# A convolution stage whose output statistics are taken behind each pair of mixed rows, with two scale requests a batch and its normalisations spread over the batch end and steps 0 to 5

## The chip, the cores and the metric

The kernel runs on one core of a Trainium2 chip. The metric is the device time of one execution in microseconds (us), as the median of several runs. The engines are TensorE (PE in the profile, PEld for its weight loads), VectorE (DVE), ScalarE (ACT), GpSimd (POOL) and SyncE (SP), which issues the transfers. Each engine works through its own queue in order; semaphores tie the queues together.

## The reference

The program is four residual blocks in a row over x of shape (8, 1024, 256): differential attention, a ternary feed-forward layer, a gated depthwise convolution, and a mixture of experts. The change touches the third:

```python
x = x + layernorm(conv_block(layernorm(x)))

def conv_block(inputs, W1, b1, W2, b2, conv_shared_weight):   # B, T, D = 8, 1024, 256; H, K = 16, 15
    h = einsum('btd,de->bte', inputs, W1) + b1                # 256 -> 512
    a, g = split(h, 2, axis=-1)
    x = a * sigmoid(g)
    filt = softmax(conv_shared_weight)                        # one 15-tap filter for each of 16 heads
    conv = depthwise_conv(x, filt, padding='SAME')            # along t
    return einsum('btd,de->bte', conv, W2) + b2
```

`layernorm` subtracts the mean and divides by the square root of the variance plus 1e-5, over the 256 features of a row.

## The kernel before

The program is one launch, written as queues for each engine. `convolve` (from L1478) is the convolution stage; the feed-forward stage ahead of it and the experts stage behind it are interleaved with its first and last batches. It goes through the eight batches of 1024 rows in a software pipeline. In turn `b` of the main loop (`rest` of each engine, b from -1 to 8) four things run side by side:

- the gates of batch b+1: 9 steps (`CNT` = 9, n = 0 to 8), each of a window of 128 rows. TensorE forms 512 columns in seven matmuls (`gates`, L1582 and L1585), ScalarE takes the sigmoid (`sigmoid`, L1688), VectorE multiplies (`gated`, L1795). The gates use two PSUM banks, so the gates of step n wait for the product of step n-2.
- the filters of batch b, steps 0 to 5: TensorE multiplies by band matrices (`filtered`, L1598), ScalarE copies out (`copy_filtered`, L1696), TensorE turns the result (`turn_c`, L1608, from step 3 on), ScalarE copies that (`copy_turned`, L1705). Behind step 8 TensorE mixes the features (`mixed`, L1616) of 8 tiles of 128 rows (`SB` = 8), in two lots of four tiles with the last two turns of `turn_x` between them; VectorE adds the bias to each pair of tiles (`add_bias`, L1801) into `yb`.
- the input of batch b+2: VectorE takes statistics (`in_stats`, L1765, at steps 2 and 3) and, in `spread`, the means and variances (L1776, L1778); GpSimd raises variance plus eps to the power -0.5 (`Power.serve`, L1001); VectorE forms the product of mean and scale (`scales`, L1782). ScalarE normalises four tiles at step 5 and two each at steps 6 and 7 (`norm_x`, L1665), TensorE turns them (`turn_x`, L1572: half 0 at steps 6 and 7, half 1 at the batch end), ScalarE rounds (`round_x`, L1681), VectorE keeps the rest (`rest_x`, L1788).
- the output of batch b-1: VectorE takes the statistics of its 8 tiles at steps 0 and 1 (`out_stats`, L1771), `spread` at step 1, `scales` at step 3; ScalarE normalises four tiles at step 4 and four at step 5 (`norm_out`, also L1665, tile `cnv_yb`), and VectorE adds them to x at steps 6 and 7 (`finish`, L1807). SyncE stores the batch, then loads batch b+3 into the same buffer.

GpSimd answers the scale requests in the order of the list `requests`: one for the output and one for the input in each turn. In the program's order of GpSimd, all but the last of them stand ahead of two requests of the experts stage (`moe_first`) and the last one behind. Turn 7 has no gates to compute, and `after` runs parts of the experts stage in turns 7 and 8: in turn 8, step 1, the experts' group scores on VectorE, and at step 3 the first SiLU on ScalarE (L2313) and the first product with it on VectorE (L2465).

The order of ScalarE around the change, within a step, is:

```python
if b >= 1 and n in (4, 5):
    norm_out(b - 1, n - 4)
if b + 2 < B and n == 5:
    norm_x(b + 2, 0, 0, GT)
if b + 2 < B and n in (6, 7):
    round_x(b + 2, 0, n - 6)
    norm_x(b + 2, 1, (n - 6) * GT // 2, (n - 5) * GT // 2)
```

Of the kernel before, what the change touches and what calls it, by code (L numbers as in the profile page):

```python
# [22 lines left out]
GT = 4  # L23
# [1323 lines left out]
def project_attend_ffn_conv_experts(nc, I, C, parts, values, heads, x_in, x_mid, x_conv, x_out):  # L1347
# [4 lines left out]
    with ExitStack() as ctx:  # L1352
# [56 lines left out]
        def _(pool):  # L1409
# [11 lines left out]
            cnv.gpsimd(pool, B, 2 * B - 1)  # L1421
            moe_first, moe_rest = moe.gpsimd(pool)
            moe_first()
            cnv.gpsimd(pool, 2 * B - 1, 2 * B)
# [53 lines left out]
def convolve(nc, ctx, I, C, x_in, x_out, low, merge_ends, banks, merged, rows_stored):  # L1478
# [33 lines left out]
    for b in range(-2, B + 1):  # L1512
        requests += [("out", b - 1)] * (b >= 1) + [("in", b + 2)] * (b + 2 < B)
# [41 lines left out]
    def gpsimd(pool, first, end):  # L1555
        for k, (kind, b) in enumerate(requests):
            if first <= k < end:
                n = ("in", "out").index(kind)
                power.serve(nc, pool, var[:, n], rstd[:, n], k)
# [103 lines left out]
    def scalar(act):  # L1663
# [43 lines left out]
        def norm_out(b, h):  # L1707
            act.wait_ge(out_scale, b + 1)
            for t in range(h * GT, (h + 1) * GT):
                ins = scaled(yb[:, t], yb[:, t], 1, t)  # L1710
            ins.then_inc(yn_ready, 1)
# [15 lines left out]
        def rest(ffn_out, after):  # L1727
            for b in range(-1, B + 1):
                for n in range(CNT):
# [8 lines left out]
                    if b >= 1 and n in (4, 5):  # L1738
                        norm_out(b - 1, n - 4)
                    if b + 2 < B and n == 5:  # L1740
                        norm_x(b + 2, 0, 0, GT)
# [9 lines left out]
                if b + 2 < B:  # L1751
                    for c in range(EC):
                        round_x(b + 2, 1, c)

        return ffn_part, rest

    def vector(v):
# [9 lines left out]
        def out_stats(b, h):  # L1767
            if h == 0:
                v.wait_ge(yo_read, (b + 1) * (SB // 2))
            for t in range(h * GT, (h + 1) * GT):  # L1770
                out_chain.mark(v.bn_stats(stats[:, 1, t, :], yb[:, t]))  # L1771

        def spread(n, chain):
            chain.wait()
            for t in range(SB):
                chain.mark(v.bn_aggr(mv[:, n, t, :], stats[:, n, t, :]))  # L1776
            chain.wait()
            power.request(v.tensor_scalar(var[:, n], mv[:, n, :, 1], EPS, None, ALU.add))  # L1778

        def scales(n, k, ready):  # L1780
            power.receive(v, k)
            v.scalar_tensor_tensor(out=nmr[:, n], in0=mv[:, n, :, 0], scalar=-1.0, in1=rstd[:, n], op0=ALU.mult, op1=ALU.mult).then_inc(ready, 1)  # L1782
# [27 lines left out]
        def ffn_part(g, n):  # L1810
# [10 lines left out]
            if g == G - 2 and n == FM - 1:  # L1821
# [12 lines left out]
                scales(0, asked["in", 0], in_scale)  # L1834
# [5 lines left out]
        def rest(ffn_stats, ffn_scales, ffn_finish, after):  # L1840
            for b in range(-1, B + 1):
                for n in range(CNT):
# [8 lines left out]
                    if b >= 1 and n < 2:  # L1851
                        out_stats(b - 1, n)
                        if n == 1:
                            spread(1, out_chain)
                    if b + 2 < B and n in (2, 3):
                        in_stats(b + 2, n - 2)
                        if n == 3:
# [850 lines left out]
```

## Time and profile before

| | |
|---|---|
| median of 3 runs (lowest to highest) | 3365.51 us (3363.77 to 3369.1) |
| span of the profiled execution, first to last instruction | 3355.1 us |
| median time less that span, what lies around the instructions | 10.4 us |
| TensorE busy | 3168.1 us (94%) |
| VectorE busy | 2670.6 us (80%) |
| ScalarE busy | 2308.5 us (69%) |
| GpSimd busy | 1764.4 us (53%) |
| mean granted TensorE clock, as a share of full speed | 0.978 |
| the convolution's main loop, turns 0 to 8 | from 2502.9 to 2771.5 us of the span |

The profile has one execution; its own time is known as its span alone. Busy shares are averages over all stages, most of the span being attention. The stage of this change is about 270 us of 3355, so it must be read in its own window, where the ends of the waits tell which engine the others stand behind.

### The profile page before, as it was taken

How to read it: one execution, taken by the hardware profiler on the slowest of the kernel's cores; microseconds unless marked ns; L12 is line 12 of the kernel's file. 1: busy time of each engine (PE TensorE's matmuls, PEld its weight loads, DVE VectorE, ACT ScalarE, POOL GpSimd, SP SyncE). 2: the span in 40 equal slices, each digit the busy share in tenths (PEclk: the TensorE clock that was granted, in tenths of full speed). 3: DMA queues.
4: the chain of work that ended last, by engine and by line, in shares of the span. 5: the costliest groups of instructions: out<-in, count | busy, mean ns of one | idle time of the engine just before them, and what ended most of it. 6: DMA issues, size and time to landing. Idle time of an engine off the chain costs nothing.

```text
span 3355.1 us, 114037 instructions
## 1 busy us (share of the span) xinstructions
PE 3168.1 (94%) x45502; PEld 2167.5 (65%) x45502; DVE 2670.6 (80%) x6068; ACT 2308.5 (69%) x4989; POOL 1764.4 (53%) x3173
## 2 busy tenths in 40 slices
PE   8999899999999999999999998999989989969987
PEld 6776455565555555555555555888877776648863
DVE  7887899999999999999999992666665548856657
ACT  5665588788778878887888886677665456635533
POOL 1441377777777777777777775111110115646652
PEclk9999899999999999999999999999999999989999
DMA  7788533333333333333333313222144115446658
GB/s 235 237 276 262 91 87 86 86 80 85 82 84 86 85 80 84 87 86 85 80 83 84 86 45 101 76 87 84 51 124 123 59 57 160 123 137 189 197 174 323
DMA packets 381497, 396.59 MB, mean 118 GB/s; under 512 B 121704, under 2 KB 294760, under 8 KB 378920
## 3 DMA queue, kind: packets, MB, share of 16 engines
q1 hardware_dynamic: 366088, 349.32, 37.7%
q0 software_dynamic: 13728, 37.83, 3.1%
q8 instruction: 362, 5.93, 0.8%
q10 hardware_dynamic: 1152, 2.14, 0.2%
q14 instruction: 167, 1.37, 0.2%
HBM read 230.29 MB, written 157.25 MB: 116 GB/s over the span
## 4 chain that ended last, share of the span: by engine, by line
PE 69%; POOL 8%; DVE 6%; SPq 5%; ACT 4%; DMA 4%; issue 3%; POOLq 0%; ACTq 0%; DVEq 0%
PE att_st L720 12%; PE att_pv L788 10%; PE att_ring L748 6%; PE att_ring L720 4%; SPq L694 4%; PE prj_qk L572 4%; PE ffn_hp L1155 3%; PE ffn_ya L1136 3%; PE ffn_hp L2236 3%; PE ffn_yo L1166 3%; PE ffn_ya L1585 2%; POOL att_orms L881 2%; DMA att_ops_more<-att_mpart 2%; PE ffn_yo L1616 2%; PE prj_v L553 2%
## 5 line engine op out<-in xcount | busy, mean ns | idle before, releaser
L835 ACT ACTIVATE att_p<-att_st 128x512 f32<-128x512 f32 (+3 forms) x3072 | 1309.2, 493 | 364.9 <-PE att_st L720 349.8
L921 DVE TENSOR_REDUCE att_mcol<-att_ring 128x1 f32<-128x512 f32 (+1 forms) x2048 | 1225.7, 649 | 89.5 <-PE att_ring L720 45.4
L720 PE MATMUL att_st<-att_ops_more 99*32 99x512 bf16 (+3 forms) x9216 | 704.2, 326 | 18.9 <-DMA att_ops_more<-att_mpart 16.7
L907 POOL TENSOR_SCALAR_AFFINE_SELECT att_p<-att_p 128x512 f32<-128x512 f32 x512 | 325.8, 637 | 323.1 <-ACT att_p L835 311.2
L788 PE MATMUL att_pv<-att_p,att_va_more 128*32 128x512 f32 (+3 forms) x4608 | 484.0, 486 | 4.3 <-POOL att_p L907 2.4
L720 PEld LDWEIGHTS att_st<-att_ops_more 99*32 99x32 bf16 x9216 | 275.0, 96 | 286.0 <-ACT att_p L835 95.4
L748 PE MATMUL att_ring<-att_ops_more 96*32 96x256 bf16 (+5 forms) x6912 | 386.3, 286 | 0.1
L720 PE MATMUL att_ring<-att_ops_more 96*32 96x512 bf16 x3072 | 320.4, 383 | 1.2 <-DMA att_va_more<-values 1.2
L753 PE MATMUL att_ring<-c_mask,c_identb 128*32 128x32 bf16 (+2 forms) x5632 | 302.8, 187 | 0.0
L720 PE MATMUL att_st<-att_ops 99*32 99x512 bf16 (+3 forms) x3072 | 239.7, 328 | 12.9 <-DMA att_ops<-att_mpart 12.6
L748 PEld LDWEIGHTS att_ring<-att_ops_more 96*32 96x32 bf16 x6912 | 174.7, 96 | 98.7 <-DVE att_mcol L921 26.4
L1001 POOL TENSOR_TENSOR ffn_rstd<-ffn_var,c_neghalf 128x4 f32<-128x4 f32 x48 | 48.4, 1008 | 355.2 <-DVE ffn_var L1266 355.1
L881 POOL TENSOR_TENSOR att_orms<-att_orms,c_neghalf 128x8 f32<-128x8 f32 x128 | 213.4, 1667 | 10.7
L753 PEld LDWEIGHTS att_ring<-c_mask,c_identb 128*32 128x32 bf16 x5632 | 179.8, 96 | 55.7 <-issue 14.3
L2124 POOL DMA_INDIRECT moe_outs<-moe_work,moe_ident_u x158 | 153.7, 973 | 108.1 <-DVE moe_ident_u L2561 78.9
L788 PEld LDWEIGHTS att_pv<-att_p,att_va_more 128*32 128x32 f32 x4608 | 142.7, 109 | 67.4 <-ACT att_p L835 16.4
L868 POOL TENSOR_TENSOR att_osum<-att_osum 128x128 f32<-128x128 f32 (+3 forms) x512 | 158.6, 310 | 40.1
L923 DVE TENSOR_REDUCE att_mcol<-att_ring 128x2 f32<-128x512 f32 x256 | 174.5, 682 | 0.9 <-PE att_ring L753 0.9
L1001 POOL TENSOR_TENSOR cnv_rstd<-cnv_var,c_neghalf 128x8 f32<-128x8 f32 x16 | 27.1, 1695 | 262.7 <-DVE cnv_var L1778 262.7
L788 PE MATMUL att_pv<-att_p,att_va 128*32 128x512 f32 (+3 forms) x1536 | 161.7, 486 | 0.0
L720 PEld LDWEIGHTS att_st<-att_ops 99*32 99x32 bf16 x3072 | 94.3, 97 | 99.0 <-issue 28.9
L2100 POOL DMA_INDIRECT moe_rows<-moe_work,moe_slot x112 | 109.7, 979 | 61.9 <-issue 31.7
(352 smaller groups left out, 7151.6 us busy)
## 6 DMA issues: line engine op xcount, KB each, us to landing
att_ops_more<-parts SPq DMA_DIRECT2D x1152, 64.0 KB, 3.0
parts<-prj_pt SPq DMA_DIRECT2D x128, 384.0 KB, 4.0
att_ops<-parts SPq DMA_DIRECT2D x384, 64.0 KB, 2.9
moe_work<-moe_rows SPq DMA_DIRECT2D x79, 261.0 KB
values<-prj_vs SPq DMA_DIRECT2D x16, 1024.0 KB, 6.5
heads<-att_ofin SPq DMA_DIRECT2D x128, 128.0 KB, 2.6
ffn_os<-heads SPq DMA_DIRECT2D x16, 1024.0 KB, 4.9
c_xw<-moe_outs SPq DMA_DIRECT2D x16, 1024.0 KB, 10.0
```

Source lines behind the costliest of these rows:

```text
L572: ins = nc.tensor.matmul(qk[n % 4][:], w.bitcast(F32R), xs[b][:, c].bitcast(F32R), start=(one == 0 and c == 0), stop=(one == 2 and c == EC ...
L720: ins = nc.tensor.matmul(out[row:row + VC], stationary[:, row:row + VC], moving, start=start, stop=stop, tile_position=(0, row))
L748: nc.tensor.matmul(one[row:row + VC, x * w + start:x * w + stop], of[:, row:row + VC], moving, start=(x == 0 and y == 0), stop=False, tile ...
L753: ins = nc.tensor.matmul(last[row:row + VC], C["identb"][:, row:row + VC], bcast(C["mask"][:, row:row + VC].unsqueeze(1), [P, len(item), VC]),
L788: ins = nc.tensor.matmul(op[row:row + VC, off:GN], va[t % SL][:, a, j, :], pr[:, g % R, b, off:GN], start=(j == 0), stop=(j == HB * (half ...
L835: act.activation(pr[:, g % R, b, off:GN], stp[(t * NST + n) % NS][:, off:GN], ACT.Exp, scale=SCALE).then_inc(exp_done, 1)
L868: done.link(pool.tensor_tensor(osum[:, :, :, :, 0:w], osum[:, :, :, :, 0:w], osum[:, :, :, :, w:2 * w], ALU.add))
L881: steps.link(pool.tensor_tensor(orms[:], orms[:], C["neghalf"][:, 0:2 * HB].rearrange("p (a b) -> p a b", a=2), ALU.pow))
L907: pool.affine_select(out=d, in_=d, compare_op=ALU.is_ge, fill=0.0, base=0, pattern=[[0, 4], [1, P]], channel_multiplier=-1).then_inc(maske ...
L921: ins = v.tensor_reduce(to[:, h, c, i % HB if c else i:(i % HB if c else i) + 1], of[:, 0:w], AX.X, ALU.max)
L923: ins = v.tensor_reduce(to[:, h, :, i], of[:, 0:2 * w].rearrange("p (c n) -> p c n", c=2), AX.X, ALU.max)
L2124: pool.indirect_dma_start(out=outs[:, :], out_offset=bass.IndirectOffsetOnAxis(ap=ident_u[:, i % IB, t:t + 1], axis=0), in_=yo[:, i % XB, ...
```

## The change

Statistics of the output are taken in four pairs of tiles, each right behind a bias add, partly in the same turn (pairs 0 and 1 with their scale request, at the batch end; pairs 2 and 3 behind the last bias add, their request at step 0 of the next turn). `requests` holds three entries a batch in place of two: an output request has four columns and names its half. ScalarE normalises output tiles 0 and 1 at the batch end, tile 2 at step 0, tile 3 at step 1, tiles 4 and 5 at step 2, tiles 6 and 7 at step 3. The first half of the input is normalised in pairs at steps 4 and 5, its statistics are taken at steps 1 and 2, and `finish` stands at steps 4 and 5.

```diff
-            cnv.gpsimd(pool, B, 2 * B - 1)
+            cnv.gpsimd(pool, B, 3 * B - 2)
             moe_first, moe_rest = moe.gpsimd(pool)
             moe_first()
-            cnv.gpsimd(pool, 2 * B - 1, 2 * B)
+            cnv.gpsimd(pool, 3 * B - 2, 3 * B)
...
-        requests += [("out", b - 1)] * (b >= 1) + [("in", b + 2)] * (b + 2 < B)
+        requests += [("out", b - 1, 1)] * (b >= 1) + [("in", b + 2, 0)] * (b + 2 < B) + [("out", b, 0)] * (0 <= b < B)
...
-        def norm_out(b, h):
-            act.wait_ge(out_scale, b + 1)
-            for t in range(h * GT, (h + 1) * GT):
+        def norm_out(b, first, end):
+            act.wait_ge(out_scale, 2 * b + first // GT + 1)
+            for t in range(first, end):
                 ins = scaled(yb[:, t], yb[:, t], 1, t)
-            ins.then_inc(yn_ready, 1)
+            if end % GT == 0:
+                ins.then_inc(yn_ready, 1)
...
-                    if b >= 1 and n in (4, 5):
-                        norm_out(b - 1, n - 4)
-                    if b + 2 < B and n == 5:
-                        norm_x(b + 2, 0, 0, GT)
+                    if b >= 1 and n < 2:
+                        norm_out(b - 1, 2 + n, 3 + n)
+                    if b >= 1 and n in (2, 3):
+                        norm_out(b - 1, 2 * n, 2 * n + 2)
+                    if b + 2 < B and n in (4, 5):
+                        norm_x(b + 2, 0, (n - 4) * GT // 2, (n - 3) * GT // 2)
...
+                if 0 <= b < B:
+                    norm_out(b, 0, 2)
...
-        def out_stats(b, h):
-            if h == 0:
-                v.wait_ge(yo_read, (b + 1) * (SB // 2))
-            for t in range(h * GT, (h + 1) * GT):
+        def out_stats(b, n):
+            v.wait_ge(yo_read, b * (SB // 2) + n + 1)
+            for t in range(2 * n, 2 * n + 2):
                 out_chain.mark(v.bn_stats(stats[:, 1, t, :], yb[:, t]))
...
-                    if b >= 1 and n < 2:
-                        out_stats(b - 1, n)
-                        if n == 1:
-                            spread(1, out_chain)
-                    if b + 2 < B and n in (2, 3):
-                        in_stats(b + 2, n - 2)
-                        if n == 3:
-                            if b + 2 >= 1:
-                                v.wait_ge(xn_ready, 2 * (b + 2))
-                            spread(0, in_chain)
-                    if b >= 1 and n == 3:
-                        scales(1, asked["out", b - 1], out_scale)
+                    if b >= 1 and n == 0:
+                        spread(1, out_chain, GT, SB)
+                    if b >= 1 and n == 2:
+                        scales(1, asked["out", b - 1, 1], out_scale, GT, SB)
+                    if b + 2 < B and n in (1, 2):
+                        in_stats(b + 2, n - 1)
+                    if b + 2 < B and n == 3:
+                        if b + 2 >= 1:
+                            v.wait_ge(xn_ready, 2 * (b + 2))
+                        spread(0, in_chain)
                     if b + 2 < B and n == 4:
-                        scales(0, asked["in", b + 2], in_scale)
-                    if b >= 1 and n in (6, 7):
-                        finish(b - 1, n - 6)
+                        scales(0, asked["in", b + 2, 0], in_scale)
+                    if b >= 1 and n in (4, 5):
+                        finish(b - 1, n - 4)
...
                     add_bias(b, 0)
+                    out_stats(b, 0)
                     add_bias(b, 1)
                     after(b, CNT)
+                    out_stats(b, 1)
+                    spread(1, out_chain, 0, GT)
                 if b + 2 < B:
                     for c in range(EC):
                         rest_x(b + 2, 1, c)
                 if 0 <= b < B:
                     add_bias(b, 2)
+                    scales(1, asked["out", b, 0], out_scale, 0, GT)
                     add_bias(b, 3)
+                    out_stats(b, 2)
+                    out_stats(b, 3)
```

`spread` and `scales` work on the tiles `first:end` that they are given, and `serve` of an output request on the columns of its half.

## Rows read from the trace of the kernel before

**Rows 1.** The page's first line.
```profile
span 3355.1 us, 114037 instructions
```

**Rows 2.** Waits of TensorE from 2500 to 2780 us: us in total, times, longest.
```profile
PE ffn_tp L1572 <- ACT cnv_xn L1665: 18.0, 6, 3.4
```

**Rows 3.** Stretch of turn 0: PE, PEld, DVE, ACT, POOL busy us; clock; DMA; GB/s.
```profile
2502.90:2533.00 30.10, 29.22 (x165) 25.10 (x162) 13.44 (x36) 15.50 (x35) 1.64 (x1) 1.00 1.07 325
```

**Rows 4.** Timeline of TensorE, turns 0 to 6: start, duration, instructions [idle before <-releaser].
```profile
2502.89 0.48 PE L1582 MATMUL ffn_ya<-cnv_bias_p,cnv_inside 128*128 128x512 f32 x1
...
2520.21 0.66 PE L1572 MATMUL ffn_tp<-c_ident,cnv_xn 128*128 128x128 f32 x4 [0.88 <-ACT cnv_xn L1665]
...
2532.91 0.59 PE L1582 MATMUL ffn_ya<-cnv_bias_p,cnv_inside 128*128 128x512 f32 x1
...
2606.45 0.49 PE L1582 MATMUL ffn_ya<-cnv_bias_p,cnv_inside 128*128 128x512 f32 x1
...
2616.10 0.46 PE L1608 MATMUL ffn_tp<-c_ident,cnv_cs 114*128 114x114 f32 x3
...
2617.56 0.62 PE L1585 MATMUL ffn_ya<-cnv_cw1l,cnv_xh 128*128 128x512 f32 x2
2621.60 0.83 PE L1572 MATMUL ffn_tp<-c_ident,cnv_xn 128*128 128x128 f32 x4 [3.42 <-ACT cnv_xn L1665]
...
2706.46 0.59 PE L1582 MATMUL ffn_ya<-cnv_bias_p,cnv_inside 128*128 128x512 f32 x1
```

**Rows 5.** Stretch behind the wait of turn 3, same columns.
```profile
2621.60:2625.90 4.30, 4.30 (x17) 3.51 (x18) 2.19 (x4) 2.17 (x5) 0.00 (x0) 0.60 0.00 0
```

**Rows 6.** Timeline of ScalarE in turn 3.
```profile
2603.65 0.38 ACT L1688 ACTIVATE cnv_sg<-ffn_ya 128x256 f32<-128x256 f32 x1 [4.43 <-PE ffn_ya L1585]
...
2614.65 2.07 ACT L1665 ACTIVATE cnv_yb<-cnv_yb,cnv_nmr,cnv_rstd 128x256 f32<-128x256 f32 x4
...
2617.17 0.46 ACT L1705 ACTIVATE cnv_ct<-ffn_tp 128x342 f32<-128x342 f32 x1
2617.51 2.08 ACT L1665 ACTIVATE cnv_yb<-cnv_yb,cnv_nmr,cnv_rstd 128x256 f32<-128x256 f32 x4
2619.47 2.07 ACT L1665 ACTIVATE cnv_xn<-cnv_xs,cnv_nmr,cnv_rstd 128x256 f32<-128x256 f32 x4
```

**Rows 7.** Timeline of VectorE in turns 2, 3 and 7.
```profile
2600.30 0.69 DVE L1801 TENSOR_TENSOR cnv_yb<-ffn_yo,cnv_cb 128x512 f32<-128x512 f32 x1 [0.25 <-PE ffn_yo L1616]
...
2608.20 0.64 DVE L1776 BATCH_NORM_AGGREGATE cnv_mv<-cnv_stats 128x2 f32<-128x6 f32 x8
...
2611.24 1.40 DVE L1765 BATCH_NORM_STATS2 cnv_stats<-cnv_xs 128x6 f32<-128x256 f32 x4
2612.74 0.64 DVE L1776 BATCH_NORM_AGGREGATE cnv_mv<-cnv_stats 128x2 f32<-128x6 f32 x8
...
2615.34 0.17 DVE L1782 SCALAR_TENSOR_TENSOR cnv_nmr<-cnv_mv,cnv_rstd 128x8 f32<-128x8 f32 x1 [1.35 <-POOL cnv_rstd L1001]
...
2744.00 1.22 DVE L1807 TENSOR_TENSOR cnv_xs<-cnv_xs,cnv_yb 128x1024 f32<-128x1024 f32 x1
```

**Rows 8.** Line L1001 on GpSimd, 2500 to 2760 us: duration ns min/median/max.
```profile
L1001 POOL TENSOR_TENSOR cnv_rstd<-cnv_var,c_neghalf x13: 1637/1638/1641, 2514.8 to 2739.0; 128x8 f32<-128x8 f32 x13
L1001 POOL TENSOR_TENSOR moe_rstd<-moe_var,c_neghalf x2: 1009/1460/1912, 2741.0 to 2744.2; 128x4 f32<-128x4 f32 x2
```

**Rows 9.** Timeline of ScalarE in turns -1, 7 and 8.
```profile
2495.52 2.08 ACT L1665 ACTIVATE cnv_xn<-cnv_xs,cnv_nmr,cnv_rstd 128x256 f32<-128x256 f32 x4 [2.98 <-DVE cnv_nmr L1782]
...
2740.98 2.07 ACT L1665 ACTIVATE cnv_yb<-cnv_yb,cnv_nmr,cnv_rstd 128x256 f32<-128x256 f32 x4 [1.36 <-DVE cnv_nmr L1782]
...
2758.66 1.28 ACT L2313 ACT_TABLE_LOAD   x1
2761.61 0.69 ACT L2313 ACTIVATE moe_work<-ffn_tp,c_xb 128x512 f32<-128x512 f32 x1 [1.66 <-PE ffn_tp L2160]
2766.23 4.04 ACT L1665 ACTIVATE cnv_yb<-cnv_yb,cnv_nmr,cnv_rstd 128x256 f32<-128x256 f32 x8 [3.94 <-DVE cnv_nmr L1782]
```

More of the change, by code:

```diff
@@ L1555, in gpsimd @@
     def gpsimd(pool, first, end):
[L1556 to L1559, printed above, removed]
+        for k, (kind, b, h) in enumerate(requests):
+            if first <= k < end and kind == "in":
+                power.serve(nc, pool, var[:, 0], rstd[:, 0], k)
+            elif first <= k < end:
+                half = slice(h * GT, (h + 1) * GT)
+                power.serve(nc, pool, var[:, 1, half], rstd[:, 1, half], k)
     def tensor(pe):
@@ L1765, in in_stats, with spread, scales @@
                 in_chain.mark(v.bn_stats(stats[:, 0, t, :], xs[:, b % XB, t]))
-        def out_stats(b, h):
-            if h == 0:
-                v.wait_ge(yo_read, (b + 1) * (SB // 2))
-            for t in range(h * GT, (h + 1) * GT):
+        def out_stats(b, n):
+            v.wait_ge(yo_read, b * (SB // 2) + n + 1)
+            for t in range(2 * n, 2 * n + 2):
                 out_chain.mark(v.bn_stats(stats[:, 1, t, :], yb[:, t]))
-        def spread(n, chain):
+        def spread(n, chain, first=0, end=SB):
             chain.wait()
-            for t in range(SB):
+            for t in range(first, end):
                 chain.mark(v.bn_aggr(mv[:, n, t, :], stats[:, n, t, :]))
             chain.wait()
-            power.request(v.tensor_scalar(var[:, n], mv[:, n, :, 1], EPS, None, ALU.add))
-        def scales(n, k, ready):
+            power.request(v.tensor_scalar(var[:, n, first:end], mv[:, n, first:end, 1], EPS, None, ALU.add))
+        def scales(n, k, ready, first=0, end=SB):
             power.receive(v, k)
-            v.scalar_tensor_tensor(out=nmr[:, n], in0=mv[:, n, :, 0], scalar=-1.0, in1=rstd[:, n], op0=ALU.mult, op1=ALU.mult).then_inc(ready, 1)
+            v.scalar_tensor_tensor(out=nmr[:, n, first:end], in0=mv[:, n, first:end, 0], scalar=-1.0, in1=rstd[:, n, first:end],
+                                   op0=ALU.mult, op1=ALU.mult).then_inc(ready, 1)
         def rest_x(b, h, c):
@@ L1833, in ffn_part @@
                 v.tensor_tensor(bias_p[0:2].bitcast(F32R), bias_t, bias_h, ALU.add).then_inc(bias_steps, 1)
-                scales(0, asked["in", 0], in_scale)
+                scales(0, asked["in", 0, 0], in_scale)
             if g == G - 1 and n == FM - 1:
```

## The prediction

> **What bounds the kernel now.** I read the page first: a span of 3355.1 us [rows 1], nearly all of it outside this change. The stage of the change is short, so the second view is the list of TensorE's own waits in its window. One entry leads it: TensorE's turns of the input (L1572) wait for ScalarE's normalisation of it (L1665) six times, 18.0 us in all, 3.4 the longest [rows 2]. That is one wait in each of turns 0 to 5, the turns that still have an input to prepare.
>
> The timeline of TensorE shows its place and size [rows 4]. In turn 3 the gates of step 6 end at 2617.56 + 0.62 = 2618.18, and the turn of the input that follows begins at 2621.60: 3.42 idle. In turn 0 the same wait is 0.88. The turns from first gate to first gate (L1582, step 0) take 2532.91 - 2502.89 = 30.02 us for turn 0, and (2706.46 - 2532.91) / 5 = 34.71 us for each of turns 1 to 5. All five have the 3.42. The difference of 4.69 us is more than the difference of the waits, 2.54. The other 2.15 us is the clock: in turn 0, with its short wait, the granted clock is 1.00 throughout [rows 3]; in the 4.30 us behind the long wait it is 0.60, most of them at the lower level of 1.2 GHz and the last at 2.4 [rows 5]. So a turn without the wait takes 30.02 - 0.88 = 29.14 us, if nothing else comes last.
>
> Why ScalarE is late is in its own timeline [rows 6]. `norm_out` puts four output tiles at step 4 (2614.65) and four at step 5 (2617.51), and the four input tiles that TensorE wants stand behind them, 2619.47 to 2621.54. Turn 0 has no output to normalise, hence its 0.88. VectorE is not the cause: the factor of the input is made at 2615.34 [rows 7], 4.1 us before ScalarE comes to it. Early in the turn ScalarE has room: it waited 4.43 us for the sigmoid of step 0 [rows 6].
>
> **The change part by part.** *The eight output normalisations leave steps 4 and 5 (ScalarE).* Eight take 2.07 + 2.08 us. One more costs about 0.49 behind another (2619.47 - 2617.51, by four) and a pair 1.1. They go to the batch end (two), steps 0 and 1 (one each), steps 2 and 3 (two each); the input's four go to steps 4 and 5 in pairs. The last pair then stands only behind the copy of step 5's turn. TensorE ends that turn at 2616.10 + 0.46 = 2616.56 [rows 4]; the copy (L1705) costs 0.34 before the next instruction starts (2617.17 to 2617.51), the pair 1.1, the hand-over 0.1: ready at about 2618.1. TensorE arrives at 2618.18. So the wait falls from 3.42 to between 0 and 0.3, and such a short one has left the clock at 1.00 (turn 0's 0.88). I take 0. Were the copy and the pair each 0.3 late, the wait would still be under turn 0's.
>
> *Is the factor there in time?* Its statistics move one step up, to steps 1 and 2. In step 3 VectorE begins the second half of them at 2611.24, right behind the product of the gates, and aggregates at 2612.74 [rows 7]. Now it aggregates where the statistics stood, at 2611.3. From the aggregation to the factor it took 2615.34 + 0.17 - 2612.74 = 2.8, so the factor is there at 2614.1. ScalarE comes to the first pair at 2614.65, the place of the old output tiles. Margin 0.5.
>
> *Output statistics.* The eight (1.40 for four [rows 7]) only move: pairs 0 and 1 in between the bias adds. The aggregation of eight tiles (0.64) becomes two of four. Added per turn are one small instruction for the variance and one for the factor (0.17 each) and a second GpSimd power. Before the third bias add (2600.30 [rows 7]) VectorE gets a pair of statistics twice (0.70 each), four aggregations (0.35) and 0.17. The first pair falls into its wait for the next mixed tiles, the rest is 1.2, of which 0.25 was idle: the add begins by 2601.5 at the latest and ends at 2602.2. Its bank is next wanted in the following turn. A power of four columns costs 1.01 [rows 8] and runs beside it. The factor of half 0 is thus there by 2602.4, and ScalarE's pair ends by 2603.5. The sigmoid of step 0 began at 2603.65. Half 1 asks at step 0, gets its answer in 1.01 and is used at step 2, more than 3 us on.
>
> The power has been dearer: one of the two of four columns took 1.91 us, and the trace has VectorE's 128x1024 sum of two SBUF tensors (L1807) at the same time, from 2744.00 [rows 7, 8]. The Trainium skill, "GPSIMD Engine Reference", Specifications, says that GpSimd shares its SBUF interface with VectorE and contends with instructions that have two SBUF inputs. By this rule nothing is added, as the new requests run beside bias adds and gates, which read PSUM; by the dear row, each answer would come 0.9 later, the pair would end at 2604.4 and the sigmoid of step 0 would be 0.8 late.
>
> *Who waits behind the new wait.* At the batch end ScalarE waits for half 0's factor with the sigmoid of step 0 behind it. VectorE's product needs that, and the gates of step 2, which want the bank back, begin at 2606.45 [rows 4]. Sigmoid (0.38) and a product of about the same end at 2604.5: 2.0 us of cover. VectorE waits for GpSimd there too, with the fourth bias add behind it, whose bank is wanted a turn later. Both are hidden, at nothing.
>
> *`finish` two steps up* (steps 4 and 5): VectorE had room there, and the store and the load behind it go out sooner. Nothing waits for them; price 0.
>
> *Turn -1.* ScalarE waits 2.98 us for the factor of batch 1 [rows 9]. One group of statistics (1.40) less stands ahead of it at step 3; it comes about 1.2 sooner. Bounds 0 and 2.98; I take 1.2, by the 1.40.
>
> *Turns 6 to 8.* Turn 6 has no input and next to no wait: 0. In turn 7 there are no gates, and ScalarE's queue is what TensorE follows: a wait of 1.36 at 2740.98 goes, and two of eight output tiles (1.0) are done before it: 2.4. Bounds: 0 if the experts' own factors come last there, 3.4 if the wait for the mix frees more. In turn 8 the output goes to steps 0 to 3 and now stands *ahead* of the experts' first SiLU. Before, the SiLU (2761.61) ran in the shadow of a 3.94 wait that ended at 2766.23 [rows 9]. Its table load (1.28 at 2758.66) may now come behind the output tiles, unhidden; on the other side the wait starts from 1.4 less of statistics and four tiles (2.0) less are behind it. I take 0, bounds -2.0 and +1.3. The Trainium skill, "ScalarE: Activation LUTs", What ACT_TABLE_LOAD costs, counts a switch of tables at some 2.66 us with its drain; the row shows 1.28. By the page the sum would be 1.4 less at most, if the load is unhidden.
>
> **Sum.** 5 x (34.71 - 29.14) = 27.85; turn 0: 0.88; turn -1: 1.2; turn 7: 2.4. Together 32.3 us. The span goes from 3355.1 to 3322.8; the median of 3365.5 lies 10.4 above that span, which I keep: 3333.2.
>
> **The rivals.**
> *The wait shrinks but stays (0.17).* My margins on ScalarE are 0.1 to 0.5 us. If the pairs end 1 to 1.5 us behind TensorE in each of the five turns and the clock stays, the gain is 5 to 7.5 less: 3338 to 3341. If the clock falls each time too, another 5 x 2.15: 3349 to 3352. For it: ScalarE has two waits of its own per step, and each pair stands in the path of the next sigmoid. Against it: it waited for TensorE in the early steps, the room used.
>
> *The factor is the new last (0.05), the change does not do what it says.* ScalarE would then hold the sigmoid of step 5 too. Needed: a factor more than 0.5 late, for instance by an input that lands late for statistics one step up. The gain of the five turns would be halved: 3347. Against it: turn -1 alone shows such a wait, the load is issued a turn ahead.
>
> *Slower (0.04): the new wait at the batch end.* It decides once the factor of half 0 comes more than 2.0 + 5.57 = 7.6 us behind my 2602.4. At 10 us late each of five turns would lose 2.4, 12 us, less the 4.5 of the other places: 3373. It needs a power of some 11 us where the dearest of four columns is 1.91 [rows 8].
>
> *The tail loses it (0.03):* SiLU and table load delay the first expert groups by several us: 3338 to 3342; inside the range.
>
> **How the numbers follow.** The main case has 0.71, own range 3328 to 3339 (bounds of turns -1, 7 and 8, and 0.3 us of rest wait in five turns). The range of 3328 to 3347 takes in the first half of the first rival and the tail. No change that a measurement of this kernel can tell is within 0.2%, 6.7 us. Faster by more: all but the slower case and part of the second: 0.93; within: 0.03; slower: 0.04.
>
> **What the profile after would show.** Right: no wait of L1572 for L1665 over 0.9 us in turns 0 to 5, granted clock 1.00 through each turn, turns of 29.1 to 29.5 us, ScalarE's `cnv_yb` spread over steps, a first gate of turn 6 some 30 us sooner than 2706.46. Wrong: 0.60 stretches still behind step 6, a wait of TensorE for a product of step 0, or a turn 8 in which VectorE waits for the SiLU by over 2 us. I would be wrong most likely through ScalarE's small margins, or through a wait I see nowhere now because ScalarE's hid it.

## The result, and the profile after

| | before | after |
|---|---|---|
| median (lowest to highest, runs) | 3367.3 us (3363.8 to 3374.4, 4) | 3337.7 us (3331.1 to 3345.8, 4) |
| span of the profiled execution | 3355.1 | 3329.4 |
| mean granted clock | 0.978 | 0.978 |

The ratio is 0.9911, 95% interval 0.9897 to 0.9925: 30 us, 0.9%, faster. The forecast was 3333.2 with a range of 3328 to 3347. Both profiled executions are faster than the median of their kernel: 3329.4 is the span of the 3331.1 run, the fastest of four.

The list of TensorE's waits in the stage comes first, from 2500 us on. The wait that led it, 18.0 us in six [rows 2], is gone from turns 0 to 5. The one entry below is turn -1's, and the first line belongs to turn 8 (1.7 before):

```profile
PE ffn_ya L2193 <- DVE moe_work L2476: 4.5, 1, 4.5
PE ffn_tp L1574 <- ACT cnv_xn L1667: 2.1, 1, 2.1
PE ffn_tp L1610 <- ACT cnv_ct L1707: 1.9, 1, 1.9
```

Turn -1 waited before too; it lies ahead of the window of [rows 2]. There TensorE stood twice:

```profile
2493.95 0.50 PE L1582 MATMUL ffn_ya<-cnv_bias_p,cnv_inside 128*128 128x512 f32 x1 [1.83 <-DVE cnv_glu L1795]
2497.65 0.66 PE L1572 MATMUL ffn_tp<-c_ident,cnv_xn 128*128 128x128 f32 x4 [1.82 <-ACT cnv_xn L1665]
```

After, the first of these is 0.32 and the second 2.07. With one group of statistics less ahead of them on VectorE, the gates' product and the input's factor both come 1.5 sooner in the turn; the input's tiles, now in two pairs, are ready 1.2 sooner.

Two stretches of that stage, turn 1 and 29 us of turn 4 (columns as in [rows 3]), have TensorE busy throughout at a clock of 1.00, where 0.50 to 0.63 stood in the 4.30 us behind the five long waits (0.60 in [rows 5]):

```profile
2534.60:2563.80 29.20, 29.20 (x164) 25.13 (x163) 18.78 (x58) 18.83 (x41) 3.65 (x3) 1.00 0.48 147
2622.00:2651.00 29.00, 29.00 (x162) 24.95 (x162) 18.58 (x58) 18.83 (x41) 3.66 (x3) 1.00 0.23 73
```

TensorE's timeline, to be held against [rows 4]: turn 4 begins at 2622.07 and lasts to 2651.22, 29.15 us, and the turn of the input at step 6 (2638.52) follows its gates with no idle time. The first row is the wait left in turn -1.

```profile
2500.38 0.65 PE L1574 MATMUL ffn_tp<-c_ident,cnv_xn 128*128 128x128 f32 x4 [2.07 <-ACT cnv_xn L1667]
...
2622.07 0.59 PE L1584 MATMUL ffn_ya<-cnv_bias_p,cnv_inside 128*128 128x512 f32 x1
...
2637.99 0.62 PE L1587 MATMUL ffn_ya<-cnv_cw1l,cnv_xh 128*128 128x512 f32 x2
2638.52 0.66 PE L1574 MATMUL ffn_tp<-c_ident,cnv_xn 128*128 128x128 f32 x4
...
2651.22 0.59 PE L1584 MATMUL ffn_ya<-cnv_bias_p,cnv_inside 128*128 128x512 f32 x1
```

ScalarE, turns 4 and 8, against [rows 6, 9]. The new wait is the one of 2.47, and the sigmoid of step 0 behind it still waits 0.86 for TensorE. The second input pair (2637.39) ends at 2638.47, 0.05 ahead of TensorE. In the last rows the SiLU and its table load stand behind the output tiles.

```profile
2622.12 1.10 ACT L1667 ACTIVATE cnv_yb<-cnv_yb,cnv_nmr,cnv_rstd 128x256 f32<-128x256 f32 x2 [2.47 <-DVE cnv_nmr L1788]
2624.08 0.38 ACT L1690 ACTIVATE cnv_sg<-ffn_ya 128x256 f32<-128x256 f32 x1 [0.86 <-PE ffn_ya L1587]
...
2635.08 1.09 ACT L1667 ACTIVATE cnv_xn<-cnv_xs,cnv_nmr,cnv_rstd 128x256 f32<-128x256 f32 x2
...
2637.39 1.08 ACT L1667 ACTIVATE cnv_xn<-cnv_xs,cnv_nmr,cnv_rstd 128x256 f32<-128x256 f32 x2
...
2735.83 2.08 ACT L1667 ACTIVATE cnv_yb<-cnv_yb,cnv_nmr,cnv_rstd 128x256 f32<-128x256 f32 x4 [2.84 <-DVE cnv_nmr L1788]
2737.93 1.28 ACT L2324 ACT_TABLE_LOAD   x1
2739.22 0.69 ACT L2324 ACTIVATE moe_work<-ffn_tp,c_xb 128x512 f32<-128x512 f32 x1
```

VectorE: the factors of half 0 and of the input in turn 4, and the experts' first product, which now waits for that SiLU.

```profile
2621.94 0.15 DVE L1788 SCALAR_TENSOR_TENSOR cnv_nmr<-cnv_mv,cnv_rstd 128x4 f32<-128x4 f32 x1
...
2634.34 0.16 DVE L1788 SCALAR_TENSOR_TENSOR cnv_nmr<-cnv_mv,cnv_rstd 128x8 f32<-128x8 f32 x1
...
2740.05 0.75 DVE L2476 SCALAR_TENSOR_TENSOR moe_work<-ffn_yo,c_xb,moe_work 128x512 f32<-128x512 f32 x1 [2.24 <-ACT moe_work L2324]
```

GpSimd's powers, ns min/median/max, against [rows 8]:

```profile
L1001 POOL TENSOR_TENSOR cnv_rstd<-cnv_var,c_neghalf x22: 1007/1008/1639, 2516.0 to 2734.1; 128x4 f32<-128x4 f32 x16, 128x8 f32<-128x8 f32 x6
L1001 POOL TENSOR_TENSOR moe_rstd<-moe_var,c_neghalf x4: 1008/1462/1912, 2713.9 to 2755.8; 128x4 f32<-128x4 f32 x4
```

**Where the time came from.** Cut at TensorE's own instructions, the two profiled executions differ so: turn -1, 21.04 to 19.81; turn 0, 30.02 to 29.04; turns 1 to 5, 173.55 to 145.70; turn 6 to the first filters of turn 7, 27.97 to 27.46; from there to the first mix, 15.91 to 13.15; from it to the experts' first down projection (L2182 before, L2193 after), 25.51 to 26.42. Together 294.00 less 261.58, 32.4 us. Of these, 6.7 us come back outside the stage: the stretch ahead of turn -1 is 3.96 longer, the one behind that projection 2.76, which leaves the spans' 25.7.

One more thing sits in the last figure, the clock. The first sixteen products of turn 7's mix took 4.27 us before and 5.13 after, where sixteen at full clock take the 3.70 of the lower row:

```profile
2720.97 5.13 PE L1618 MATMUL ffn_yo<-cnv_cw,cnv_ct 128*128 128x256 f32 x16
2725.95 1.85 PE L2160 MATMUL ffn_hp<-c_gw,moe_sh 128*128 128x16 f32 x16
2727.65 3.70 PE L1618 MATMUL ffn_yo<-cnv_cw,cnv_ct 128*128 128x256 f32 x16
```

With the sixteen products put at 3.70 in both, the stretch is 24.94 before and 24.99 after: apart from the clock, the change as a whole moved turn 8 by nothing that counts.

### The profile page after: what moved, and what is told of

Read it like the earlier page. It is cut to its first block, busy times and chain, and to the rows that moved or that the text cites. A ratio compares the mean times of both kernels' runs of the same rounds, so it can differ in the third digit from the quotient of the medians.

```text
span 3329.4 us, 114068 instructions
## 1 busy us (share of the span) xinstructions
PE 3164.6 (95%) x45502; PEld 2159.1 (65%) x45502; DVE 2674.2 (80%) x6084; ACT 2311.2 (69%) x4989; POOL 1774.0 (53%) x3181
## 4 chain that ended last, share of the span: by engine, by line
PE 67%; POOL 9%; SPq 6%; DVE 6%; DMA 5%; ACT 3%; issue 3%; POOLq 0%; ACTq 0%; DVEq 0%
PE att_st L720 12%; PE att_pv L788 9%; PE att_ring L748 5%; SPq L694 5%; PE att_ring L720 4%; PE prj_qk L572 4%; PE ffn_ya L1136 3%; PE ffn_hp L1155 3%; PE ffn_ya L1587 3%; PE ffn_hp L2247 3%; PE ffn_yo L1166 3%; POOL att_orms L881 2%; DMA att_ops_more<-att_mpart 2%; POOL att_p L907 2%; PE ffn_yo L1618 2%
## 5 line engine op out<-in xcount | busy, mean ns | idle before, releaser
L1001 POOL TENSOR_TENSOR ffn_rstd<-ffn_var,c_neghalf 128x4 f32<-128x4 f32 x48 | 48.4, 1008 | 357.1 <-DVE ffn_var L1266 357.0
L1001 POOL TENSOR_TENSOR cnv_rstd<-cnv_var,c_neghalf 128x4 f32<-128x4 f32 (+1 forms) x24 | 30.1, 1255 | 222.1 <-DVE cnv_var L1784 222.1
```

## The experiments

One table serves them all. "wait" is TensorE's for the input at step 6 in turns 1 to 5; "turn" their mean length; "turn 7" from its first filters to the first mix; "turn 8" from that mix to the experts' down projection, less what the first sixteen products took over 3.70 us. The experiments fall into three sittings on three chips, and the kernel before took another time in each, so a time is to be held against that of its own sitting: 3376.7 for again, silu_early, one_request and x_first; 3373.0 (one run) for stats_only, back2, back4 and in_back; 3365.4 for tail_late, back6 and before_again.

| kernel | turn -1 | turn 0 | wait | turn | turn 7 | turn 8 | span |
|---|---|---|---|---|---|---|---|
| before | 21.04 | 30.02 | 3.42 | 34.71 | 15.91 | 24.94 | 3355.1 |
| before_again | 21.06 | 30.01 | 3.42 | 34.51 | 15.92 | 24.92 | 3353.8 |
| after | 19.81 | 29.04 | 0 | 29.14 | 13.15 | 24.99 | 3329.4 |
| again | 19.79 | 29.03 | 0 | 29.13 | 13.15 | 24.98 | 3340.9 |
| stats_only | 19.52 | 30.01 | 3.42 | 34.71 | 14.43 | 22.78 | 3365.1 |
| x_first | 22.86 | 30.01 | 1.45 | 32.75 | 15.91 | 24.94 | 3363.6 |
| back2 | 21.12 | 29.04 | 0.88 | 30.12 | 13.14 | 23.98 | 3346.7 |
| back4 | 21.13 | 29.04 | 1.87 | 31.12, one 32.72 | 13.14 | 22.77 | 3355.8 |
| back6 | 21.37 | 29.04 | 2.85 | 34.07 | 13.48 | 22.77 | 3354.8 |
| in_back | 21.31 | 29.53 | 0.40 | 29.64 | 12.96 | 24.97 | 3349.9 |
| one_request | 21.36 | 29.04 | 0 | 29.22 | 15.90 | 27.35 | 3344.1 |
| silu_early | 21.15 | 29.04 | 0 | 29.14 | 13.15 | 22.78 | 3334.7 |
| tail_late | 19.79 | 29.04 | 0 | 29.14 | 13.14 | 22.76 | 3329.0 |

Turn -1 of x_first runs the same instructions as that of the kernel before and took 22.86 us. Behind the same wait for the product (1.83) its clock fell, to 0.50 in the 4.0 us behind the next wait.

**again**: the kernel after, unchanged.

> The changed kernel once more, nothing edited. In the first two profiles the convolution lost 32.4 us from turn -1 to the experts' first down projection, the sum the prediction had, but the whole span only 25.7: the stages ahead of it took 4.0 more and those behind it 2.8 more, with the same instructions. Theory 1, the stages ahead and behind vary from run to run: the convolution again takes 241.8 us (within 0.5) from the first gate of turn 0 to that down projection, the other stages differ by several us either way, and the ratio over five rounds lies near 0.990 (33 us). Theory 2, the change costs something outside its stage: the stages ahead again take about 4 us and those behind about 3 us more than in the kernel before, and the ratio stays at 0.9925 (25 us).

Measured 3339.1 us median (3331.4 to 3342.6, 4 runs) against 3376.7 (3362.6 to 3383.7, 17 runs): ratio 0.9881, 0.9860 to 0.9902. Turns -1 to 8 repeat within 0.05 us; the 11.5 us between the spans lie outside, 7.4 of them ahead of turn -1. Theory 2, a loss outside the stage with a ratio of 0.9925, lies outside this interval. In us the interval is 33 to 47 here, and it was 25 to 35 for the first pair: the stage's 32.4 lies in that one and at the edge of this, the 25.7 of the two first spans at the edge of that one and far from this. So what this change is worth must be read from the stage, and not from the spans of one pair.

**before_again**: the kernel before, unchanged.

> The kernel before, unchanged, profiled a second time. Theory that the convolution repeats within 0.3 us and the stages around it do not: from the first gate of turn 0 to the experts' first down projection 272.7 to 273.3 (before 272.96), turns 1 to 5 together 173.3 to 173.9, while the stretch ahead of turn -1 is some microseconds over its 2481.85, as in the other kernels (2485 to 2502). Rival, that the change itself made that stretch longer: it stays at 2480 to 2484.

Measured 3355.5 us (one run), stage from turn 0 to the down projection 271.7, outside the 272.7 to 273.3 expected, turns 1 to 5 172.6. The waits are the same 3.42; what differs is the time at the lower clock behind them: the five turns were 34.2 to 35.4. The stretch ahead was 2475.8. The rival's 2480 to 2484 is not met either. With 2481.9 these are the two shortest of the thirteen profiles, the others having 2484.0 to 2502.6. Part of that is the sitting. In this one tail_late and back6, with the change, have 2484.0 and 2485.5, some 9 more. In the sitting of again, silu_early, one_request and x_first all four have 2490.8 to 2493.7, and x_first, which has none of the change's new instructions, is level with the rest (2491.8). One kernel varies there by more than the 4 us in question (before 6.0, after 7.4); whether the change adds some of it stays open. Behind the stage before_again has 585.2, among the 582.0 to 586.1 of the kernels with the change: the 2.8 of the first pair is not the change's.

**stats_only**: statistics, requests and input statistics as after; ScalarE's order as before, and `finish` too. As edits of the kernel after:

```diff
-                    if b >= 1 and n < 2:
-                        norm_out(b - 1, 2 + n, 3 + n)
-                    if b >= 1 and n in (2, 3):
-                        norm_out(b - 1, 2 * n, 2 * n + 2)
-                    if b + 2 < B and n in (4, 5):
-                        norm_x(b + 2, 0, (n - 4) * GT // 2, (n - 3) * GT // 2)
+                    if b >= 1 and n in (4, 5):
+                        norm_out(b - 1, (n - 4) * GT, (n - 3) * GT)
+                    if b + 2 < B and n == 5:
+                        norm_x(b + 2, 0, 0, GT)
...
-                if 0 <= b < B:
-                    norm_out(b, 0, 2)
...
-                    if b >= 1 and n in (4, 5):
-                        finish(b - 1, n - 4)
+                    if b >= 1 and n in (6, 7):
+                        finish(b - 1, n - 6)
```

> The changed kernel with ScalarE's order and the sums of VectorE put back: output tiles four each at steps 4 and 5, the input's four at step 5, finish at steps 6 and 7. Statistics and the two requests stay early. Theory, early statistics alone are worth nothing, since ScalarE's queue sets the wait: 3.42 us at step 6 of turns 1 to 5, the clock near 0.6 behind it, turns of 34.3 to 35.5. Rival, a part of the gain comes from statistics that no longer stand before the gates' products: turns under 33.5.

Measured 3366.9 us beside 3373.0 of before (one run each). Wait 3.42, turns 34.71, as before to the hundredth. VectorE's and GpSimd's half of the change is worth nothing in turns 0 to 5; it is worth 1.5 in each of turns -1 and 7 and 2.2 in turn 8.

**x_first**: the kernel before with the four input tiles of step 5 ahead of the second four output tiles.

```diff
-                    if b >= 1 and n in (4, 5):
-                        norm_out(b - 1, n - 4)
+                    if b >= 1 and n == 4:
+                        norm_out(b - 1, 0)
                     if b + 2 < B and n == 5:
                         norm_x(b + 2, 0, 0, GT)
+                    if b >= 1 and n == 5:
+                        norm_out(b - 1, 1)
```

> The kernel BEFORE with one swap on ScalarE: at step 5 the input's four tiles ahead of the output's second four. Statistics, requests and finish as before. Theory, the order of ScalarE's queue alone makes the wait, and a wait that ends sooner keeps the clock: TensorE waits 1.3 to 1.5 us at step 6 in place of 3.42, the clock stays at 1.00, but the four output tiles now delay the sigmoid of step 6, the rounding and the product, so that 1 to 2 us come back as waits of steps 7 and 8: turns of 31.5 to 32.5, a gain of 11 to 16 us of the 30. Rival, nothing is gained because what is given at step 6 is taken whole at steps 7 and 8: turns of 34 or more.

Measured 3367.6 us (12 runs), ratio 0.9975, 0.9959 to 0.9992; turns 32.75, just over the expected band. The wait is shorter by 1.97 and the clock stayed at 1.00, which should have given some 4 us a turn; the waits say why it gave 1.96:

```profile
PE ffn_tp L1572 <- ACT cnv_xn L1665: 9.2, 7, 1.5
PE ffn_tp L1608 <- DVE cnv_xl L1790: 9.0, 5, 1.8
```

The four output tiles now stand ahead of the rounding, VectorE's rest behind it comes late, and TensorE waits 1.80 for it in each turn. Order alone moves the wait; the room in the early steps is what removes it.

**back2, back4, back6**: the kernel after with two, four or six of the eight output tiles put back at step 5, ahead of the second input pair. `finish` goes with its tiles: its second half to step 6, in back6 both halves to steps 6 and 7. The edit of back4; back2 moves tiles 6 and 7 alone, back6 tiles 2 and 3 as well:

```diff
-                    if b >= 1 and n in (2, 3):
-                        norm_out(b - 1, 2 * n, 2 * n + 2)
+                    if b >= 1 and n == 5:
+                        norm_out(b - 1, 4, 8)
...
-                    if b >= 1 and n in (4, 5):
-                        finish(b - 1, n - 4)
+                    if b >= 1 and n in (4, 6):
+                        finish(b - 1, (n - 4) // 2)
```

> The changed kernel with output tiles 6 and 7 moved from step 3 to step 5, ahead of the input's second pair (the second finish at step 6). Theory, ScalarE's queue sets it: the pair puts 1.0 us ahead of the input's, TensorE waits 1.0 to 1.2 us at step 6, the clock stays at 1.00 and a turn takes 30.1 to 30.4. Rival, any wait at that place costs the clock too: turns of 32 or more.

> The changed kernel with output tiles 4 to 7 at step 5, ahead of the input's second pair (the second finish at step 6). Theory: 2.0 us ahead of it, TensorE waits 2.0 to 2.3 us. If a wait of this length leaves the clock at 1.00, a turn takes 31.2 to 31.6; if the clock falls as behind 3.42 us, 33 or more. The waits of 1.8 us in turn -1 left it at 1.00, those of 3.42 did not; I expect it to stay (0.6).

> The kernel after, with six of eight output tiles (2 to 7) put ahead of the second input pair of step 5. Theory that each pair of tiles in front of the input costs about 1.0 us of wait: wait 2.85 in turns 0 to 5 and, where the clock stays at 1.00, turns of 32.1; where it falls behind the wait, 34 and over, since with four tiles and a wait of 1.87 the clock fell in one turn of five. Rival, that the clock depends on something else than the wait's length: it falls in no more than one turn of five again, all others 32.1.

Measured 3348.4, 3357.5 and 3356.5 us (one run each). The wait is 0.88, 1.87, 2.85: each further pair adds 0.98 or 0.99. The first two waits are 0.1 under the bands expected, and turn 0, which has no output tiles, has none in back6 either. Against the 29.14 of after, the turn is 0.98 longer in back2 and 1.98 in back4 while the clock holds, and 4.93 in back6, 2.08 more than its wait. At 1.87 the clock fell in one turn of five, at 2.85 in all five, and so did the 3.42 of before; the rival of back6 is out. Two turns of back4 behind the same wait: the second gates' products take 0.62 and then 1.04.

```profile
2597.61 0.66 PE L1574 MATMUL ffn_tp<-c_ident,cnv_xn 128*128 128x128 f32 x4 [1.87 <-ACT cnv_xn L1667]
...
2598.81 0.62 PE L1587 MATMUL ffn_ya<-cnv_cw1h,cnv_xl 128*128 128x512 f32 x2
...
2628.74 0.66 PE L1574 MATMUL ffn_tp<-c_ident,cnv_xn 128*128 128x128 f32 x4 [1.87 <-ACT cnv_xn L1667]
...
2629.94 1.04 PE L1587 MATMUL ffn_ya<-cnv_cw1h,cnv_xl 128*128 128x512 f32 x2
```

And back6, where it fell each time:

```profile
2555.26 1.11 PE L1574 MATMUL ffn_tp<-c_ident,cnv_xn 128*128 128x128 f32 x4 [2.85 <-ACT cnv_xn L1667]
...
2557.45 1.02 PE L1587 MATMUL ffn_ya<-cnv_cw1h,cnv_xl 128*128 128x512 f32 x2
```

**in_back**: the input's statistics back at steps 2 and 3, the rest as after.

```diff
-                    if b + 2 < B and n in (1, 2):
-                        in_stats(b + 2, n - 1)
+                    if b + 2 < B and n in (2, 3):
+                        in_stats(b + 2, n - 2)
```

> The changed kernel with the input's statistics back at steps 2 and 3. Theory, the factor then comes 1.4 us later than in the changed kernel, at about the time 0.6 us behind ScalarE's arrival at the first pair; the sigmoid of step 5 is held with it, part of the delay is taken up by ScalarE's room at step 5, TensorE waits 0.3 to 0.7 us at step 6 and a turn takes 29.4 to 29.8. Rival, the prediction's second rival as priced there: half the gain of a turn is lost, 31.9. Rival, no effect: 29.14.

Measured 3351.6 us (one run). The factor does become the last: ScalarE waits for it ahead of the first input pair (turn 3), and TensorE for ScalarE in each of turns 0 to 5.

```profile
2626.62 1.09 ACT L1667 ACTIVATE cnv_xn<-cnv_xs,cnv_nmr,cnv_rstd 128x256 f32<-128x256 f32 x2 [0.78 <-DVE cnv_nmr L1788]
```

```profile
PE ffn_tp L1574 <- ACT cnv_xn L1667: 2.4, 6, 0.4
```

The factor stands 1.4 later in the turn than in the kernel after. It costs 0.50 a turn, 2.5 for the five. So the statistics' step up is needed, but a factor this late does not cost what the second rival was priced at.

**one_request**: the eight output scales asked for in one request at step 0, as ScalarE's output tiles then go four to step 2 and four to step 3.

```diff
-                    if b >= 1 and n < 2:
-                        norm_out(b - 1, 2 + n, 3 + n)
                     if b >= 1 and n in (2, 3):
-                        norm_out(b - 1, 2 * n, 2 * n + 2)
+                        norm_out(b - 1, (n - 2) * GT, (n - 1) * GT)
...
-                if 0 <= b < B:
-                    norm_out(b, 0, 2)
...
                     if b >= 1 and n == 0:
-                        spread(1, out_chain, GT, SB)
-                    if b >= 1 and n == 2:
-                        scales(1, asked["out", b - 1, 1], out_scale, GT, SB)
+                        spread(1, out_chain)
...
+                    if b >= 1 and n == 1:
+                        scales(1, asked["out", b - 1, 0], out_scale)
```

The request, its factor and its place in GpSimd's list at the batch end go as well.

> The changed kernel with one scale request of eight columns a batch, made at step 0 and taken at step 1, and the output tiles four each at steps 2 and 3; nothing at the batch end nor at steps 0 and 1. Statistics stay where the change has them. Theory, the two requests are worth only what ScalarE's queue gains by the four tiles done before step 2: ScalarE reaches the first input pair 0.9 us late and the second likewise, TensorE waits 0.8 us at step 6 of turns 1 to 5, the clock stays at 1.00, a turn takes 29.9 in place of 29.14, 4 us in all. Rival A, the room of ScalarE at steps 4 and 5 takes it up: turns of 29.1. Rival B, sigmoids come so late that the gates wait as well: turns over 31.

Measured 3345.2 us (3341.2 to 3354.6, 6 runs), ratio 0.9911, 0.9893 to 0.9929. The turns are 29.22, not 29.9: what the four tiles delay is made up by step 6. Its cost lies in turn 7 (2.75 to the first mix) and turn 8 (2.36), where ScalarE waits for the one factor with the SiLU behind it:

```profile
2747.54 4.04 ACT L1667 ACTIVATE cnv_yb<-cnv_yb,cnv_nmr,cnv_rstd 128x256 f32<-128x256 f32 x8 [5.67 <-DVE cnv_nmr L1784]
```

The two requests earn their place at the end of the pipeline, not in its steady turns.

**silu_early**: in turn 8 the first SiLU goes to step 1, ahead of half 1's output tiles.

```diff
-            if b == B and n == 3:
+            if b == B and n == 1:
                 silu(0, 0)
```

> The changed kernel with the experts' first SiLU in turn 8 two steps earlier (behind step 1 in place of step 3), so ahead of output tiles 4 to 7. Theory, the SiLU and its table load behind the output tiles cost the 2.24 us that VectorE waits for it: the table load and the SiLU fall into ScalarE's wait of 2.84 us for the second half's factor, VectorE's wait goes, and the stretch from the first matmul of the filters of turn 7 to the first down projection (39.6 us) is 2.0 to 2.3 us shorter. Rival, another step is last there (the factor of the experts' third group on VectorE): under 0.5 us shorter. The median moves by at most 2.3 us, about what five rounds can resolve.

Measured 3337.6 us (3330.2 to 3353.8, 6 runs), ratio 0.9889, 0.9866 to 0.9912, beside 0.9881 of again: no difference that these runs tell. In the stage, turn 8 is 2.21 shorter, as expected, and the first sixteen products took 4.11, another 1.0 that is the clock's and not the edit's. VectorE no longer waits for the SiLU, which runs in the shadow of ScalarE's wait:

```profile
2738.36 1.28 ACT L2324 ACT_TABLE_LOAD   x1
2739.66 0.69 ACT L2324 ACTIVATE moe_work<-ffn_tp,c_xb 128x512 f32<-128x512 f32 x1
2741.18 2.07 ACT L1667 ACTIVATE cnv_yb<-cnv_yb,cnv_nmr,cnv_rstd 128x256 f32<-128x256 f32 x4 [0.84 <-DVE cnv_nmr L1788]
```

**tail_late**: silu_early, and in turn 7 output tiles 4 to 7 behind the copies.

```diff
-                    if b >= 1 and n in (2, 3):
+                    if b >= 1 and b != B - 1 and n in (2, 3):
                         norm_out(b - 1, 2 * n, 2 * n + 2)
...
                     copy_turned(b, 1, 2)
+                    if b == B - 1:
+                        norm_out(b - 1, GT, SB)
```

> The kernel with the first SiLU ahead of the output tiles, and in turn 7 the second four output tiles are normalised behind the copy of the second turned row instead of in steps 2 and 3. Theory that ScalarE's queue sets turn 7 (TensorE's filters follow its copies and activations there): the four tiles are about 2.0 us of ScalarE; the stretch from the last filters' start to the first mix gets 1.5 to 2.0 shorter than its 13.15, and a part of it is given back before the experts' first down projection, where the tiles then stand; conv to the first down projection 236.5 to 238 against 238.55. Rival, that turn 7 is set by TensorE's own chain and VectorE's banks: 13.1 as before and the stretch behind it up to 2 longer. Turns 0 to 5 unchanged at 29.14 by both. Whole time within 0.1% of the kernel it is made from.

Measured 3333.4 us (3328.7 to 3348.6, 6 runs) against 3365.4, ratio 0.9918, 0.9897 to 0.9939. Turn 7 stays at 13.14: the theory falls, and the rival has the number with the wrong reason. ScalarE gets its room, and spends it on a wait for the experts' own factor, with the copies that TensorE needs behind it:

```profile
2714.35 2.07 ACT L2318 ACTIVATE moe_sh<-moe_sh,moe_nmr,moe_rstd 128x256 f32<-128x256 f32 x4 [2.09 <-DVE moe_nmr L2414]
2716.33 0.77 ACT L1707 ACTIVATE cnv_ct<-ffn_tp 128x342 f32<-128x342 f32 x2
```

In silu_early too ScalarE begins those four tiles 0.12 behind the factor (2722.55 against 2722.27 + 0.16), with no idle time ahead of them: both came at once, so clearing one of them gives nothing. The 1.5 us that turn 8's raw stretch is over 22.76 are the clock. The intervals of this run's ratio, of silu_early's and of again's overlap: on the whole time neither edit is told from the kernel after.

## Why the prediction held, step by step

*The main cause, right.* ScalarE's eight output tiles ahead of the input made the wait, and wait and clock together were the 5.57 a turn: stats_only, with ScalarE's old order, has all of it still, back2 to back6 bring it back pair by pair. Five turns gave 27.85, the term to the hundredth, and the hundredth is chance: the time at the lower clock varies, and with the five turns of before_again it would have been 26.9.

*The times inside a turn, nearly right.* Turn 4 after stands 20.44 us behind turn 3 before. On that scale the input's factor was foretold at 2634.5 and came at 2634.50, ScalarE's first pair at 2635.1 and came at 2635.08, the second pair ready at 2638.5 and came at 2638.47, TensorE at 2638.6 and came at 2638.52. The factor of half 0 was foretold for 2622.8 at the latest and came at 2622.09. The sigmoid of step 0 stayed at its time. All powers of four columns for the convolution took 1.01; the dear 1.91 came back only among the experts' own, in turn 7, with VectorE's sum L1814 of two SBUF tensors beside it:

```profile
2713.95 1.91 POOL L1001 TENSOR_TENSOR moe_rstd<-moe_var,c_neghalf 128x4 f32<-128x4 f32 x1 [2.22 <-DVE moe_var L2408]
```

```profile
2713.78 1.22 DVE L1814 TENSOR_TENSOR cnv_xs<-cnv_xs,cnv_yb 128x1024 f32<-128x1024 f32 x1
```

So the new requests cost what the lower row said. The Trainium skill, "GPSIMD Engine Reference", Specifications, has GpSimd contend with VectorE instructions of two SBUF inputs; the trace agrees for these wide sums, while a power of turn 8 took 1.01 with the experts' narrow products of 64 columns beside it.

*The margin.* ScalarE's pair is 0.05 us ahead of TensorE. One pair more in front costs 0.98 a turn at once (back2), so the first rival was one pair of tiles away, and that 0.05 was enough rests in part on luck; what spoke against it, ScalarE's room in the early steps, is what the timeline shows used.

*Turns -1 and 0.* Foretold 1.2 and 0.88, measured 1.23 and 0.98. The 1.2 was put on the factor, which came 1.5 sooner; the pairs, which the estimate left out, take 0.27 back (stats_only, with four tiles at once, has 19.52), so its closeness is in part luck. A turn grows by 0.10 more than the idle time shown, in back2 and back4 as well. The 1.23 compares two turns at full clock. Of eight profiles with the wait of 2.07 or 2.08 in turn -1, the clock fell behind it in five, and the turn took 21.1 to 21.4. The kernel before took 21.04 and 21.06, with the clock at 1.00 and at 0.92, and the same instructions took 22.86 in x_first. So this term is 1.2 in some executions and nothing in others.

*Turn 6, missed.* Foretold 0, measured 0.51. It has no input, but the output tiles of step 5 (2722.33 to 2724.41) held ScalarE's sigmoid of step 6; VectorE's product of it ended at 2725.13, and the gates of step 8 need that bank. ScalarE before, then TensorE before and after:

```profile
2722.33 2.08 ACT L1665 ACTIVATE cnv_yb<-cnv_yb,cnv_nmr,cnv_rstd 128x256 f32<-128x256 f32 x4
2724.30 0.77 ACT L1688 ACTIVATE cnv_sg<-ffn_ya 128x256 f32<-128x256 f32 x2
```

```profile
2724.49 0.46 PE L1608 MATMUL ffn_tp<-c_ident,cnv_cs 114*128 114x114 f32 x3
2725.19 0.50 PE L1582 MATMUL ffn_ya<-cnv_bias_p,cnv_inside 128*128 128x512 f32 x1 [0.24 <-DVE cnv_glu L1795]
```

```profile
2698.38 0.46 PE L1610 MATMUL ffn_tp<-c_ident,cnv_cs 114*128 114x114 f32 x3
2698.61 0.47 PE L1584 MATMUL ffn_ya<-cnv_bias_p,cnv_inside 128*128 128x512 f32 x1
```

The gates start 0.70 behind the turn's start where they now start 0.23 behind it: 0.47 of the 0.51. The view shows 0.24 of idle time, as it counts from the end of the instruction before, which a next one without a wait overlaps. stats_only and x_first, with four output tiles still at step 5, keep the wait (27.96 and 27.98); back6, with six tiles there, has 28.40.

*Turn 7, mis-sized.* Foretold 2.4 within 0 to 3.4, measured 2.76: the earlier statistics give 1.48 of it (stats_only), where the wait was put at 1.36, and the rest is 1.28, where two tiles were put at 1.0. The lower bound named the experts' own factor as what could come last; it does, but only now that ScalarE is out of its way (tail_late).

*Turn 8, right in the sum.* Foretold 0 within -2.0 to +1.3, measured 0.05 longer with the clock taken off. Two parts cancel, both named: earlier statistics give 2.16 (stats_only), the SiLU behind the output tiles takes 2.21 (silu_early). The raw figure was 0.91 longer, of which 0.86 is the clock in the mix. One of the signs named for being wrong came true here, VectorE waiting for the SiLU by over 2 us (2.24): this place lost its 2.21, and only the earlier statistics made it good. As for the table load, its row is 1.28, and from the end of the last output tile (2737.91) to the SiLU's start it is 1.31. By the rule of the Trainium skill, "ScalarE: Activation LUTs", What ACT_TABLE_LOAD costs, 2.66 would lie there; the measurement decides for 1.28.

*The sum.* Foretold 32.3 in the stage, measured 32.4. The step that failed is the last one, that the span outside the stage stays and the 10.4 with it: it was 6.7 us longer in this pair of executions, and the median stood 8.3 over its span. That is why 3333.2 became 3337.7. The 10.4 is also not what lies around the instructions. Wherever time and span of one execution are both recorded they differ by 1.7 or 1.8 us; the rest of the 10.4, and 6.6 of the 8.3, is that the profiled execution was faster than the median. With again and before_again in place of the first pair the stage gives 31.3, as the clock fell for less time in before_again. So the sum holds to about a microsecond, and its agreement to 0.1 is chance.

*The second rival's price, wrong.* It took the loss as half the five turns' gain, 14 us; in_back, whose factor is 1.4 later than after's and holds ScalarE for 0.78, loses 2.5.

## What to carry over

When a wait of the bounding engine ends last on another engine's queue, list what that queue holds ahead of the releaser and count the gap in its instructions: here 0.98 us a pair, with the clock's 2 us a turn on top at waits of 2.85 and over. Move work to where the queue idles, then look at the ends of the pipeline separately, where in turn 8 one part of the change gave 2.2 us and another took 2.2. Judge a change of 30 us in 3350 by cutting the trace at the same instructions, since the stretch ahead moved by up to 27 us among thirteen profiles, and by up to 7 for one kernel unchanged.

## What the runs showed of the hardware

Behind a wait of 1.87 us TensorE's clock stayed at 1.00 in four of five turns and fell to its lower level in the fifth. Behind one of 2.07 in turn -1 it stayed in three profiles and fell in five; behind one of 1.82 or 1.83 there, for a product, it stayed in the profile of before and fell in before_again, x_first and in_back. Behind one of 2.85 (five turns of back6) or 3.42 (fifteen turns of before, before_again and stats_only) it fell every time. So the length of the wait alone does not tell where it falls. The first mixing products behind the idle stretches of turn 7, the same instructions in every kernel, took 3.85 to 5.34 us for sixteen at a granted clock of 0.94 to 0.67: up to 1.5 us of a stage's difference is this alone.
